# A transformer block on one core: three of the five low-half subtractions of each MLP computed on GpSimd instead of VectorE

## The chip, the cores and the metric

The program runs on one core of one Trainium2 chip. The metric is device time in microseconds (us) from start to end of the program, lower is better; the median of several runs counts. TensorE is called PE in the profile, VectorE DVE, ScalarE ACT, GpSimd POOL, and SyncE SP.

## What is computed

One block of a diffusion transformer over 8 sequences of 256 tokens with 288 features, 16 heads of 18, and an MLP of 1152, everything in float32:

```python
mod = swish(c) @ w_mod + b_mod                       # shift, scale and gate for attention and MLP
xn  = ln(x) * (1 + sc_msa) + sh_msa
q, k, v = split(xn @ w_qkv + b_qkv)                  # (8, 16 heads, 256, 18)
q, k = ln(q, g_q), ln(k, g_k)
attn = softmax(q @ k.T * 18 ** -0.5)
x   = x + g_msa * ((attn @ v) @ w_proj + b_proj)
xn2 = ln(x) * (1 + sc_mlp) + sh_mlp
h   = gelu(xn2 @ w1 + b1)
x   = x + g_mlp * (h @ w2 + b2)
```

## The kernel before

**Split matmuls.** To keep float32 accuracy at the speed of the rounded type fp32r, each matmul operand is held as a high half (the value rounded to fp32r) and a low half (the value minus its high half), and a product is the sum high times high, high times low, low times high. For the activations of the MLP, ScalarE writes the gelu twice, once in float32 (`hidden`, line 778, listed as `arena`) and once rounded (`hid_hi`, same line), and `split_hidden` (line 1041) subtracts the two into `hid_lo`.

**The MLP in five parts.** The 1152 hidden features of one sequence are nine tiles of 128. Parts 0 to 3 take two tiles (512 columns, since a tile has 256 tokens), part 4 one (256 columns). Part i goes through `up(m, i)` on PE (line 249), `gelu(m, i)` on ScalarE (line 778), `split_hidden(m, i)` (line 1041) and `down(m, i)` on PE (line 532). Two buffers alternate, so a split must also wait until `down` of the part two before has read its buffer.

**Passes.** The program is eight passes, p = 0 to 7: passes 0, 1, 6 and 7 are written out, passes 2 to 5 are one loop. Pass p computes attention of sequence p, the projections of sequence p+1 (queries, keys, values and their normalisation), and the MLP of sequence p-1. The MLP of sequence 7 comes after the last pass, alone. Each engine has its own program, written out by hand in `body`, and the engines meet only at semaphores. On each engine the instructions run in the order of its program.

**What stands around the splits.** In the second half of a pass PE does, in order: `down(0)`, `up(2)`, `stack_transpose(0)`, `down(1)`, `up(3)`, `stack_transpose(1)`, `down(2)`, `up(4)`, `stack_transpose(2)`, `ln_transpose(1, p)`, `down(3)`, `stack_transpose(3)`; `down(4)` follows in the next pass behind the first scores. `stack_transpose(q, n)` (line 457) is eight transposes: four of queries, which land in one PSUM bank, and four of keys, which land in another. The keys' bank must have been emptied first by `k_read(q, n-1)` on VectorE (line 986). `ln_transpose(1, p)` (line 433) turns the normalised rows `z` that VectorE writes in `normalise(1, p)` (lines 879 and 880, two instructions for each of two tiles). `normalise` needs the reciprocal root from GpSimd: `ln_power` (line 334) for the attention's layer norm of sequence p+2 (`ln_rstd_qkv`) and the MLP's of sequence p (`ln_rstd_mlp`). In VectorE's program `k_read(p+1, 1)` stands behind `normalise(1, p)`.

**GpSimd** has little to do: in each pass `copy_mod` (line 343, 6 columns), `qk_gain` for two tiles (line 370), a reciprocal root by Newton steps (`qk_rsqrt`, lines 352 to 362), two `ln_power` and another `copy_mod`. In the setup it also computes low halves of weights (lines 380 to 385), with the same subtraction as `split_hidden`.

Of the kernel before, what the change touches and what calls it, by code (L numbers as in the profile page):

```python
# [30 lines left out]
ALU = mybir.AluOpType  # L31
# [3 lines left out]
SEQS, SEQ, H = 8, 256, 288  # L35
# [6 lines left out]
FT = MLP // P  # L42
MU = (FT + 1) // 2
# [21 lines left out]
def dit_block(nc, x, condT, w_mod, b_mod, w_qkv, b_qkv, g_q, g_k, w_proj, b_proj, w1, b1, w2, b2,  # L65
# [4 lines left out]
    with ExitStack() as ctx:  # L70
# [3 lines left out]
        def sem(name):  # L74
            return ctx.enter_context(nc.semaphore(name))
# [29 lines left out]
        hidden = raw_mod[:, 0:2, 3 * H:3 * H + 2 * SEQ]  # L105
# [22 lines left out]
        hid_hi = sb("hid_hi", [P, 2, 2 * SEQ], F32R)  # L128
# [89 lines left out]
        s_proj, s_pg, s_x2 = sem("proj_done"), sem("proj_gated"), sem("x2_ready")  # L218
        s_x2c = sem("x2_handed_on")
        s_up, s_gelu = sem("mlp_up_done"), sem("gelu_done")  # L220
        s_hs, s_down = sem("hidden_split"), sem("mlp_down_done")
        s_yg, s_y, s_out = sem("mlp_gated"), sem("y_ready"), sem("y_stored")

        s_ms, s_mx = sem("shift_scores_done"), sem("shift_maxima_done")
# [4 lines left out]
        def passes(engine, body):  # L229

            body(0, True, True, False, False)
            body(1, True, True, True, False)
            with engine.Fori(2, SEQS - 2) as p:
                body(p, True, True, True, True)
            body(SEQS - 2, False, True, True, True)
            body(SEQS - 1, False, False, True, True)


        def dense(pe, dst, hi, lo, tail, cols, act_moves):

# [80 lines left out]
        @block.gpsimd  # L323
        def _(pool):
            nc.gpsimd.memset(ident[:, :], 0.0).then_inc(s_ident0, 1)
            nc.gpsimd.memset(three_halves[:, :], 1.5)
            nc.gpsimd.memset(minus_half[:, :], -0.5).then_inc(s_const, 1)
            pool.wait_ge(s_ident0, 1)
            nc.gpsimd.affine_select(out=ident[:, :], in_=ident[:, :], compare_op=ALU.not_equal, fill=1.0, base=0,
                                    pattern=[[-1, P]], channel_multiplier=1).then_inc(s_ident, 1)  # L330

            def power(s_in, s_result, dst, src, n):
                pool.wait_ge(s_in, n)
                nc.gpsimd.tensor_tensor(dst, src, minus_half[:, 0:src.shape[1]], ALU.pow).then_inc(s_result, 1)

            def ln_power(which, n):
                power(s_var[which], s_rstd[which], ln_rstd[which][:, :], ln_var[which][:, :], n + 1)

            def copy_mod(which, n):

                pool.wait_ge(s_mod, 2)
                pool.wait_ge(s_xv[which], 3 * n)
                nc.gpsimd.tensor_copy(mod_cur[which][:, :, :], mod_all[:, 2 * which:2 * which + 2, :, n]).then_inc(s_modc[which], 1)

            def qk_rsqrt(q):


                steps = (q - 1) * RSQRT_STEPS
                var, r = qk_var[:, 1, :], qk_rstd[:, 1, :]
                pool.wait_ge(s_qvar, q * TILES + 2)  # L350
                pool.wait_ge(s_qkn, q * TILES)
                nc.gpsimd.tensor_tensor(qk_half[:, :], var, minus_half[:, :], ALU.mult)
                nc.gpsimd.tensor_scalar(r.bitcast(I32), var.bitcast(I32), -0.5, RSQRT_MAGIC, ALU.mult, ALU.add).then_inc(s_newton, 1)
                for i in range(3):
                    pool.wait_ge(s_newton, steps + 4 * i + 1)
                    nc.gpsimd.tensor_tensor(qk_square[:, :], r, r, ALU.mult).then_inc(s_newton, 1)
                    pool.wait_ge(s_newton, steps + 4 * i + 2)
                    nc.gpsimd.tensor_tensor(qk_square[:, :], qk_square[:, :], qk_half[:, :], ALU.mult).then_inc(s_newton, 1)
                    pool.wait_ge(s_newton, steps + 4 * i + 3)
                    nc.gpsimd.tensor_tensor(qk_square[:, :], qk_square[:, :], three_halves[:, :], ALU.add).then_inc(s_newton, 1)  # L360
                    pool.wait_ge(s_newton, steps + 4 * i + 4)
                    last = nc.gpsimd.tensor_tensor(r, r, qk_square[:, :], ALU.mult)
                    if i < 2:
                        last.then_inc(s_newton, 1)
                last.then_inc(s_qrstd, 1)

            def qk_gain(q, t):
                n = q * TILES + t
                pool.wait_ge(s_qkn, n + 1)
                nc.gpsimd.tensor_tensor(  # L370
                    q_gained[:, t, :].rearrange("p (h d) -> p h d", d=HD),
                    qk_norm[:, t, 0:H].rearrange("p (h d) -> p h d", d=HD),
                    gain[:, :].rearrange("p (o d) -> p o d", o=1).broadcast_to((P, NH, HD)), ALU.mult).then_inc(s_qg, 1)

            pool.wait_ge(s_const, 2)
            ln_power(0, 0)

            proj, mlp, low = slice(W_PROJ, W_PROJ + H), slice(W_1, W_1 + MLP), slice(2 * TAIL, STACK)
            pool.wait_ge(s_projhi, 1)
            nc.gpsimd.tensor_tensor(w_lo[:, :, proj], raw_w[:, 0:2, proj], w_hi[:, :, proj], ALU.subtract).then_inc(s_low, 1)  # L380
            pool.wait_ge(s_low, 1)
            nc.gpsimd.tensor_tensor(w_tail[low, proj], raw_w[low, 2, proj], w_tail[low, proj], ALU.subtract).then_inc(s_wproj, 1)
            pool.wait_ge(s_wproj, 1)
            pool.wait_ge(s_w1hi, 1)
            nc.gpsimd.tensor_tensor(w_lo[:, :, mlp], raw_w[:, 0:2, mlp], w_hi[:, :, mlp], ALU.subtract).then_inc(s_w1, 1)
            pool.wait_ge(s_gain, 1)
            for t in range(TILES):
                qk_gain(0, t)
            ln_power(0, 1)

            def body(p, further, more, prev, older):
                if more:
                    copy_mod(0, p + 1)
                    qk_gain(p + 1, 0)
                    qk_rsqrt(p + 1)
                    qk_gain(p + 1, 1)
                if further:
                    ln_power(0, p + 2)
                ln_power(1, p)
                copy_mod(1, p)  # L400

            passes(pool, body)


        @block.tensor
        def _(pe):
# [115 lines left out]
                last.then_inc(s_up, 1)  # L522

            def down(m, i):
                pe.wait_ge(s_hs, MU * m + i + 1)
                for t in range(TILES):
                    if i == 0:
                        nc.tensor.matmul(psum[:, t, 0:H], ones_r[:, :], b2_rows[:, :], start=True, stop=False)  # L528
                    for f in unit_tiles(i):
                        tok = slice((f % 2) * SEQ + t * P, (f % 2) * SEQ + (t + 1) * P)  # L530
                        for n, (a, w) in enumerate(((hid_hi, w2_hi), (hid_hi, w2_lo), (hid_lo, w2_hi))):
                            last = nc.tensor.matmul(psum[:, t, 0:H], a[:, i % 2, tok], w[:, f, :],  # L532
                                                    start=False, stop=(f == FT - 1 and n == 2))
                last.then_inc(s_down, 1)
# [171 lines left out]
        def _(act):  # L706
# [65 lines left out]
            def gelu(m, i):  # L772
                n = SEQ * len(range(2 * i, min(2 * i + 2, FT)))
                act.wait_ge(s_up, MU * m + i + 1)
                act.wait_ge(s_hs, MU * m + i - 1 if i >= 2 else MU * m)
                act.wait_ge(s_down, MU * m + i - 1 if i >= 2 else MU * m)
                for dst in (hidden, hid_hi):
                    last = nc.scalar.activation(dst[:, i % 2, 0:n], psum[:, hidden_bank[i % 2], 0:n], ACT.Gelu_apprx_tanh)  # L778
                last.then_inc(s_gelu, 1)
# [69 lines left out]
        def _(dve):  # L849
# [185 lines left out]
                nc.vector.tensor_tensor(x2[:, t, :], x2[:, t, :], x_res[:, t, :], ALU.add).then_inc(s_x2, 1)  # L1035

            def split_hidden(m, i):
                n = SEQ * len(range(2 * i, min(2 * i + 2, FT)))
                dve.wait_ge(s_gelu, MU * m + i + 1)
                dve.wait_ge(s_down, MU * m + i - 1 if i >= 2 else MU * m)  # L1040
                nc.vector.tensor_tensor(hid_lo[:, i % 2, 0:n], hidden[:, i % 2, 0:n], hid_hi[:, i % 2, 0:n],  # L1041
                                        ALU.subtract).then_inc(s_hs, 1)

            def gate_y(m):
# [114 lines left out]
            def body(p, further, more, prev, older):  # L1159
# [56 lines left out]
                dve.wait_ge(s_x2, p * TILES + TILES)  # L1216
                ln_statistics(1, p, x2)
                ln_variance(*([(0, p + 2)] if further else []), (1, p))
                if prev:
                    split_hidden(p - 1, 2)  # L1220
                if more:
                    k_read(p + 1, 0)
                    qk_low(p + 1, 1)
# [3 lines left out]
                normalise(1, p, x2)  # L1227
                if more:
                    k_read(p + 1, 1)
                if prev:  # L1230
                    split_hidden(p - 1, 3)
                if prev:
                    split_hidden(p - 1, 4)
                if more:
                    k_read(p + 1, 2)
                if further:
# [10 lines left out]
            gate_y(last - 1)  # L1247
            finish_y(last - 1)
            hand_on(last)
            for i in range(MU):  # L1250
                split_hidden(last, i)
            gate_y(last)
            finish_y(last)
# [23 lines left out]
```

## Time and profile before

| | us |
|---|---|
| median of 3 runs | 366.93 |
| lowest, highest run | 365.09, 366.98 |
| span of the profiled execution (first to last instruction) | 362.6 |
| one pass of the loop, from one `down(0)` to the next | 36.56 |
| PE busy in such a pass | 36.33 |
| DVE busy in such a pass | 31.12 |
| POOL busy in such a pass | 8.51 |

The page gives no whole time of the profiled execution beside its span; the median of the runs stands 4.3 us above the span, and this is what lies around it (start and end of the program). The page shows for each engine the busy time, and the timeline shows start and duration of every instruction, counted from the start of the span. All times of day below are of this count. The loop's passes repeat to a few hundredths of a microsecond, so one of them, pass 4, with its second half from 219.8 to 235.6 us, stands for all.

### The profile page before, as it was taken

How to read it: one execution, taken by the hardware profiler on the slowest of the kernel's cores; microseconds unless marked ns; L12 is line 12 of the kernel's file. 1: busy time of each engine (PE TensorE's matmuls, PEld its weight loads, DVE VectorE, ACT ScalarE, POOL GpSimd, SP SyncE). 2: the span in 40 equal slices, each digit the busy share in tenths (PEclk: the TensorE clock that was granted, in tenths of full speed). 3: DMA queues.
4: the chain of work that ended last, by engine and by line, in shares of the span. 5: the costliest groups of instructions: out<-in, count | busy, mean ns of one | idle time of the engine just before them, and what ended most of it. 6: DMA issues, size and time to landing. Idle time of an engine off the chain costs nothing.

```text
span 362.6 us, 8201 instructions
## 1 busy us (share of the span) xinstructions
PE 319.7 (88%) x2796; PEld 281.6 (78%) x2796; DVE 275.5 (76%) x776; ACT 201.0 (55%) x326; POOL 71.3 (20%) x156
## 2 busy tenths in 40 slices
PE   0879169937999999999999999999999999879895
PEld 0878056826699969995999599959995999469895
DVE  7696985777789788879887988798879876535522
ACT  1056238335666865686567656774777477733331
POOL 1026010061017001700071007100710071000000
PEclk9999758976999999999999999999999999987999
DMA  6990002001200220012001200120101010100010
GB/s 164 259 343 32 1 3 83 2 0 36 65 3 1 61 74 3 0 59 73 0 0 47 83 0 0 32 98 0 49 0 52 2 49 3 52 2 0 0 51 33
DMA packets 12510, 16.43 MB, mean 45 GB/s; under 512 B 1490, under 2 KB 11190, under 8 KB 12483
## 3 DMA queue, kind: packets, MB, share of 16 engines
q1 hardware_dynamic: 12482, 16.08, 15.2%
q8 instruction: 16, 0.26, 0.3%
q14 instruction: 12, 0.09, 0.1%
HBM read 13.69 MB, written 2.38 MB: 44 GB/s over the span
## 4 chain that ended last, share of the span: by engine, by line
PE 69%; DVE 3%; issue 2%; ACT 1%; DVEq 0%; ACTq 0%
PE psum L249 30%; PE psum L532 16%; PE psum L489 7%; PE psum L476 5%; PE psum L457 4%; PE psum L433 2%; PE psum L647 2%; PE psum L502 2%; DVE arena L1049 1%; PE psum L528 1%; ACT arena L722 0%; DVE xs_lo_mlp L914 0%; ACT arena L763 0%; PE psum L503 0%; DVE arena L1011 0%
## 5 line engine op out<-in xcount | busy, mean ns | idle before, releaser
L763 ACT ACTIVATE arena<-psum 128x1024 f32<-128x1024 f32 x64 | 61.7, 1024 | 9.0 <-PE psum L476 8.2
L778 ACT ACTIVATE arena<-psum 128x512 f32<-128x512 f32 (+1 forms) x40 | 22.1, 553 | 50.3 <-PE psum L249 50.2
L370 POOL TENSOR_TENSOR arena<-arena,gain 128x288 f32<-128x288 f32 x16 | 12.2, 761 | 192.0 <-DVE arena L967 192.0
L1041 DVE TENSOR_TENSOR hid_lo<-arena,hid_hi 128x512 fp32r<-128x512 f32 (+1 forms) x40 | 25.7, 643 | 30.0 <-ACT hid_hi L778 30.0
L457 PE MATMUL psum<-ident_r,qk_stack 128*128 128x128 f32 x256 | 29.8, 264 | 17.9 <-DVE qk_stack L978 12.0
L532 PE MATMUL psum<-w_hi,hid_hi 128*128 128x288 f32 x144 | 44.9, 312 | 0.0
L532 PE MATMUL psum<-w_lo,hid_hi 128*128 128x288 f32 x144 | 42.8, 297 | 0.0
L457 PEld LDWEIGHTS psum<-ident_r,qk_stack 128*128 128x128 f32 x256 | 27.1, 150 | 20.2 <-ACT gate_rows L801 8.4
L532 PE MATMUL psum<-w_hi,hid_lo 128*128 128x288 f32 x144 | 42.7, 297 | 0.0
L489 PE MATMUL psum<-arena,v_ext 128*32 128x256 f32 x512 | 34.5, 387 | 0.3 <-ACT arena L763 0.3
L476 PE MATMUL psum<-qT,kT 55*128 55x256 f32 x256 | 29.4, 330 | 2.7 <-DVE arena L1049 1.4
L249 PE MATMUL psum<-xs_hi_mlp,w_hi 128*128 128x256 f32 x144 | 29.5, 286 | 1.6 <-DVE xs_tail_mlp L917 1.6
L476 PEld LDWEIGHTS psum<-qT,kT 55*128 55x128 f32 x256 | 19.3, 193 | 14.9 <-issue 9.6
L249 PE MATMUL psum<-xs_lo_mlp,w_hi 128*128 128x256 f32 x144 | 28.9, 282 | 0.0
L249 PE MATMUL psum<-xs_hi_mlp,w_lo 128*128 128x256 f32 x144 | 28.6, 280 | 0.0
L730 ACT ACTIVATE arena<-psum 128x576 f32<-128x576 f32 x16 | 10.4, 649 | 32.9 <-PE psum L249 32.9
L532 PEld LDWEIGHTS psum<-w_hi,hid_hi 128*128 128x128 f32 x144 | 27.6, 191 | 0.8
L532 PEld LDWEIGHTS psum<-w_lo,hid_hi 128*128 128x128 f32 x144 | 27.5, 191 | 0.0
L744 ACT ACTIVATE qk_stack<-arena 128x576 fp32r<-128x576 f32 x32 | 21.3, 691 | 11.2 <-DVE arena L967 10.5
L532 PEld LDWEIGHTS psum<-w_hi,hid_lo 128*128 128x128 f32 x144 | 27.4, 190 | 0.0
L249 PE MATMUL psum<-w_hi,xs_hi_qkv 128*128 128x288 f32 x96 | 23.7, 329 | 1.4 <-DVE w_lo L1130 1.4
L249 PEld LDWEIGHTS psum<-xs_hi_mlp,w_hi 128*128 128x128 f32 x144 | 22.6, 189 | 2.3 <-DVE xs_tail_mlp L917 2.3
(142 smaller groups left out, 793.2 us busy)
## 6 DMA issues: line engine op xcount, KB each, us to landing
x_ln<-in_x SPq DMA_DIRECT2D x8, 288.0 KB, 2.9
arena<-in_x SPq DMA_DIRECT2D x8, 288.0 KB, 3.0
out<-arena SPq DMA_DIRECT2D x8, 288.0 KB, 2.2
arena<-in_w_mod SPq DMA_DIRECT2D x1, 1296.0 KB, 12.5
arena<-in_w SPq DMA_DIRECT2D x1, 1296.0 KB
arena<-in_w SPq DMA_DIRECT2D x1, 1152.0 KB
arena<-gate_scratch SPq DMA_DIRECT2D x8, 144.0 KB, 3.5
gate<-gate_scratch SPq DMA_DIRECT2D x8, 144.0 KB, 3.0
```

What stands on the lines that cost most here:

```text
L249: last = nc.tensor.matmul(dst, lhsT, rhs, start=(n == 0), stop=(n == len(terms) - 1))
L370: nc.gpsimd.tensor_tensor(q_gained[:, t, :].rearrange("p (h d) -> p h d", d=HD), qk_norm[:, t, 0:H].rearrange("p (h d) -> p h d", d=HD), g ...
L433: last = nc.tensor.transpose(psum[0:rows, ln_bank(which, n)[j], t * P:(t + 1) * P], z[:, t, j * P:j * P + rows], ident[:, :])
L457: last = nc.tensor.transpose(psum[:, 6 + c, k * P:(k + 1) * P].bitcast(F32R), qk_stack[:, t, c, 2 * u:2 * u + 2, :].rearrange("p h r -> p ...
L476: last = nc.tensor.matmul(psum[:, two + j, kt * SEQ:(kt + 1) * SEQ], kT[rows, u, kt * P:(kt + 1) * P], qT[rows, u, :], start=True, stop=True)
L489: last = nc.tensor.matmul(psum[32 * c:32 * c + 32, 4 + g % 2, 0:SEQ], v_ext[:, kt, 4 * g + c, :], prob[:, u % 4, j * 2 * SEQ + kt * SEQ:j ...
L532: last = nc.tensor.matmul(psum[:, t, 0:H], a[:, i % 2, tok], w[:, f, :], start=False, stop=(f == FT - 1 and n == 2))
L730: nc.scalar.activation(squares[:, t, :].rearrange("p (c n) -> p c n", c=2), psum[:, 3 * t:3 * t + 2, 0:H], ACT.Square).then_inc(s_sq, 1)
L744: nc.scalar.activation(qk_stack[:, t, c, :, 0:SHIFT].rearrange("p h (r d) -> p h r d", r=3)[:, :, places, :], src.rearrange("p (h o d) -> ...
L763: nc.scalar.activation(prob[:, u % 4, :].rearrange("p (c n) -> p c n", c=2), psum[:, score_bank(u):score_bank(u) + 2, :], ACT.Exp).then_in ...
L778: last = nc.scalar.activation(dst[:, i % 2, 0:n], psum[:, hidden_bank[i % 2], 0:n], ACT.Gelu_apprx_tanh)
L1041: nc.vector.tensor_tensor(hid_lo[:, i % 2, 0:n], hidden[:, i % 2, 0:n], hid_hi[:, i % 2, 0:n], ALU.subtract).then_inc(s_hs, 1)
```

## The change

Parts 0 and 1 of each MLP are still split on VectorE. Parts 2, 3 and 4 are split on GpSimd, with a semaphore of their own (`s_hs_late`), and `down` and `gelu` wait for whichever of the two semaphores counts their part. In GpSimd's program split 2 stands behind `qk_gain(p+1, 1)` and ahead of the two `ln_power`; splits 3 and 4 stand behind `copy_mod(1, p)`, at the end of the pass. The three splits of the last MLP stand at the end of GpSimd's program.

```diff
+        def splits_done(m, i):
+            return (s_hs, 2 * m + i + 1) if i < 2 else (s_hs_late, (MU - 2) * m + i - 1)
...
 # GpSimd
+            def split_hidden(m, i):
+                n = hidden_part(i)
+                pool.wait_ge(s_gelu, MU * m + i + 1)
+                pool.wait_ge(s_down, MU * m + i - 1)
+                nc.gpsimd.tensor_tensor(hid_lo[:, i % 2, 0:n], hidden[:, i % 2, 0:n], hid_hi[:, i % 2, 0:n],
+                                        ALU.subtract).then_inc(s_hs_late, 1)
+
             def body(p, further, more, prev, older):
                 if more:
                     copy_mod(0, p + 1)
                     qk_gain(p + 1, 0)
                     qk_rsqrt(p + 1)
                     qk_gain(p + 1, 1)
+                if prev:
+                    split_hidden(p - 1, 2)
                 if further:
                     ln_power(0, p + 2)
                 ln_power(1, p)
                 copy_mod(1, p)
+                if prev:
+                    split_hidden(p - 1, 3)
+                    split_hidden(p - 1, 4)
 
             passes(pool, body)
+            for i in range(2, MU):
+                split_hidden(SEQS - 1, i)
...
 # TensorE, down
-                pe.wait_ge(s_hs, MU * m + i + 1)
+                pe.wait_ge(*splits_done(m, i))
...
 # ScalarE, gelu
-                act.wait_ge(s_hs, MU * m + i - 1 if i >= 2 else MU * m)
+                if i >= 2:
+                    act.wait_ge(*splits_done(m, i - 2))
+                else:
+                    act.wait_ge(s_hs_late, (MU - 2) * m)
...
 # VectorE, body
                 ln_variance(*([(0, p + 2)] if further else []), (1, p))
-                if prev:
-                    split_hidden(p - 1, 2)
                 if more:
                     k_read(p + 1, 0)
                     qk_low(p + 1, 1)
...
                 normalise(1, p, x2)
                 if more:
                     k_read(p + 1, 1)
-                if prev:
-                    split_hidden(p - 1, 3)
-                if prev:
-                    split_hidden(p - 1, 4)
                 if more:
                     k_read(p + 1, 2)
...
 # VectorE, last MLP
-            for i in range(MU):
+            for i in range(2):
                 split_hidden(last, i)
```

On GpSimd, in the second half of a loop pass, before the change (what stands in brackets is the semaphore that is waited for; `arena<-arena,gain` is `qk_gain(p+1, 1)`):

```order
L370 TENSOR_TENSOR arena<-arena,gain 128x288 [waits qk_normalised]
L333 REGISTER_ALU
L334 TENSOR_TENSOR ln_rstd_qkv<-ln_var_qkv,minus_half 128x2 [waits ln_variance_qkv]
L334 TENSOR_TENSOR ln_rstd_mlp<-ln_var_mlp,minus_half 128x2 [waits ln_variance_mlp]
```

and with it, to the end of the pass:

```order
L377 TENSOR_TENSOR arena<-arena,gain 128x288 [waits qk_normalised]
L400 ISA
L401 REGISTER_ALU [waits gelu_done]
L402 TENSOR_TENSOR hid_lo<-arena,hid_hi 128x512 [waits mlp_down_done]
L340 REGISTER_ALU
L341 TENSOR_TENSOR ln_rstd_qkv<-ln_var_qkv,minus_half 128x2 [waits ln_variance_qkv]
L341 TENSOR_TENSOR ln_rstd_mlp<-ln_var_mlp,minus_half 128x2 [waits ln_variance_mlp]
L349 REGISTER_ALU [waits mod_columns_ready]
L350 ISA [waits x_modulated_mlp]
L350 COPY mod_cur_mlp<-mod_all 128x6
L404 REGISTER_ALU
```

Both reciprocal roots now stand behind a subtraction of 512 columns. On VectorE, at the same place, before the change, from the last variance to the second key copy:

```order
L872 TENSOR_SCALAR ln_var_mlp<-ln_mv_mlp 128x2 [waits ln_aggregated_mlp]
L1041 TENSOR_TENSOR hid_lo<-arena,hid_hi 128x512 [waits mlp_down_done,gelu_done]
L986 CAST kT<-psum 128x4x128 [waits scores_done,k_stack_transposed]
L978 TENSOR_TENSOR qk_stack<-arena,qk_stack 128x16x18 [waits qk_rounded]
L978 TENSOR_TENSOR qk_stack<-arena,qk_stack 128x16x18
L879 TENSOR_SCALAR z<-arena,ln_mv_mlp,ln_rstd_mlp 128x288 [waits ln_rstd_mlp,z_transposed_qkv]
L880 TENSOR_SCALAR z<-arena,ln_mv_mlp,ln_rstd_mlp 128x64
L879 TENSOR_SCALAR z<-arena,ln_mv_mlp,ln_rstd_mlp 128x288
L880 TENSOR_SCALAR z<-arena,ln_mv_mlp,ln_rstd_mlp 128x64
L986 CAST kT<-psum 128x4x128 [waits scores_done,k_stack_transposed]
```

and with it:

```order
L896 TENSOR_SCALAR ln_var_mlp<-ln_mv_mlp 128x2 [waits ln_aggregated_mlp]
L1010 CAST kT<-psum 128x4x128 [waits scores_done,k_stack_transposed]
L1002 TENSOR_TENSOR qk_stack<-arena,qk_stack 128x16x18 [waits qk_rounded]
L1002 TENSOR_TENSOR qk_stack<-arena,qk_stack 128x16x18
L903 TENSOR_SCALAR z<-arena,ln_mv_mlp,ln_rstd_mlp 128x288 [waits ln_rstd_mlp,z_transposed_qkv]
L904 TENSOR_SCALAR z<-arena,ln_mv_mlp,ln_rstd_mlp 128x64
L903 TENSOR_SCALAR z<-arena,ln_mv_mlp,ln_rstd_mlp 128x288
L904 TENSOR_SCALAR z<-arena,ln_mv_mlp,ln_rstd_mlp 128x64
L1010 CAST kT<-psum 128x4x128 [waits scores_done,k_stack_transposed] x2
```

The split is gone from between the variance and the first key copy, and the two that stood between the second and the third key copy are gone too; nothing else on VectorE moved.

## Rows read from the trace of the kernel before

**Rows 1.** The page: busy time, share of the span and instructions of each engine.

```profile
PE 319.7 (88%) x2796; PEld 281.6 (78%) x2796; DVE 275.5 (76%) x776; ACT 201.0 (55%) x326; POOL 71.3 (20%) x156
```

**Rows 2.** Busy time by stretch: start:end, length, busy of each engine, granted clock, DMA.

```profile
183.31:219.87 36.56, 36.33 (x335) 32.27 (x335) 31.12 (x91) 24.15 (x41) 8.51 (x21) 1.00 0.11 32
```

**Rows 3.** Timeline of PE, pass 4: start, duration, line, output<-inputs, shapes, count.

```profile
227.69 0.37 PE L532 MATMUL psum<-w_hi,hid_hi 128*128 128x288 f32 x1
...
230.18 0.79 PE L457 MATMUL psum<-ident_r,qk_stack 128*128 128x128 f32 x8
230.80 0.84 PE L433 MATMUL psum<-ident,z 128*128 128x128 f32 x6
231.40 0.38 PE L532 MATMUL psum<-w_hi,hid_hi 128*128 128x288 f32 x1
```

**Rows 4.** Timeline of DVE, pass 4.

```profile
225.78 0.69 DVE L1041 TENSOR_TENSOR hid_lo<-arena,hid_hi 128x512 fp32r<-128x512 f32 x1
226.39 0.68 DVE L986 CAST kT<-psum 128x512 fp32r<-128x512 f32 x1
226.99 0.82 DVE L978 TENSOR_TENSOR qk_stack<-arena,qk_stack 128x288 fp32r<-128x288 f32 x2
227.73 0.42 DVE L879 TENSOR_SCALAR z<-arena,ln_mv_mlp,ln_rstd_mlp 128x288 f32<-128x288 f32 x1
228.07 0.30 DVE L880 TENSOR_SCALAR z<-arena,ln_mv_mlp,ln_rstd_mlp 128x64 f32<-128x64 f32 x1
...
228.86 0.67 DVE L986 CAST kT<-psum 128x512 fp32r<-128x512 f32 x1
```

**Rows 5.** Timeline of ACT, pass 4: the rounded gelu of parts 2 and 3.

```profile
223.77 0.59 ACT L778 ACTIVATE hid_hi<-psum 128x512 fp32r<-128x512 f32 x1
...
227.75 0.59 ACT L778 ACTIVATE hid_hi<-psum 128x512 fp32r<-128x512 f32 x1
```

**Rows 6.** Timeline of POOL, pass 4.

```profile
224.59 0.77 POOL L370 TENSOR_TENSOR arena<-arena,gain 128x288 f32<-128x288 f32 x1 [0.94 <-DVE arena L967]
...
226.38 0.69 POOL L334 TENSOR_TENSOR ln_rstd_mlp<-ln_var_mlp,minus_half 128x2 f32<-128x2 f32 x1
227.02 0.47 POOL L343 COPY mod_cur_mlp<-mod_all 128x6 f32 x1
```

**Rows 7.** Lines 370 and 917 (durations ns min/median/max), and the setup's timeline at 21.6 us.

```profile
L370 POOL TENSOR_TENSOR arena<-arena,gain x16: 750/761/768, 42.5 to 297.4; 128x288 f32<-128x288 f32 x16
...
L917 DVE TENSOR_TENSOR xs_tail_qkv<-xv_qkv,xs_tail_qkv x8: 415/415/1521, 21.8 to 277.3; 32x256 fp32r<-32x256 f32 x8
...
21.59 1.44 POOL L380 TENSOR_TENSOR w_lo<-arena,w_hi 128x576 fp32r<-128x576 f32 x1 [12.12 <-ACT w_tail L786]
21.79 1.52 DVE L917 TENSOR_TENSOR xs_tail_qkv<-xv_qkv,xs_tail_qkv 32x256 fp32r<-32x256 f32 x1
```

**Rows 8.** Line 935 (durations ns min/median/max), and the timeline at 42.5 us.

```profile
L935 DVE TENSOR_SCALAR qk_var<-qk_sum x16: 180/181/235, 39.0 to 290.4; 128x32 f32<-128x32 f32 x16
...
42.48 0.75 POOL L370 TENSOR_TENSOR arena<-arena,gain 128x288 f32<-128x288 f32 x1 [7.29 <-DVE arena L967]
...
43.03 0.23 DVE L935 TENSOR_SCALAR qk_var<-qk_sum 128x32 f32<-128x32 f32 x1
```

**Rows 9.** Timeline of POOL and of DVE, pass 1: power and normalisation.

```profile
117.25 0.99 POOL L334 TENSOR_TENSOR ln_rstd_mlp<-ln_var_mlp,minus_half 128x2 f32<-128x2 f32 x1
...
118.35 0.43 DVE L879 TENSOR_SCALAR z<-arena,ln_mv_mlp,ln_rstd_mlp 128x288 f32<-128x288 f32 x1 [0.29 <-POOL ln_rstd_mlp L334]
```

**Rows 10.** Timeline of DVE and of PE, pass 6 (one of eight matmuls is not recorded).

```profile
301.63 0.68 DVE L986 CAST kT<-psum 128x512 fp32r<-128x512 f32 x1
...
303.03 0.70 PE L457 MATMUL psum<-ident_r,qk_stack 128*128 128x128 f32 x7
```

**Rows 11.** Timeline of ACT and of PE, last MLP, part 3.

```profile
354.16 0.59 ACT L778 ACTIVATE hid_hi<-psum 128x512 fp32r<-128x512 f32 x1
...
355.89 0.30 PE L532 MATMUL psum<-w_hi,hid_hi 128*128 128x288 f32 x1
```

More of the change, by code:

```diff
@@ L220, in dit_block @@
         s_up, s_gelu = sem("mlp_up_done"), sem("gelu_done")
-        s_hs, s_down = sem("hidden_split"), sem("mlp_down_done")
+        s_hs, s_hs_late, s_down = sem("hidden_split"), sem("late_hidden_split"), sem("mlp_down_done")
         s_yg, s_y, s_out = sem("mlp_gated"), sem("y_ready"), sem("y_stored")
@@ L238, in passes, with hidden_part @@
             body(SEQS - 1, False, False, True, True)
+        def splits_done(m, i):
+            return (s_hs, 2 * m + i + 1) if i < 2 else (s_hs_late, (MU - 2) * m + i - 1)
+        def hidden_part(i):
+            return SEQ * len(range(2 * i, min(2 * i + 2, FT)))
         def dense(pe, dst, hi, lo, tail, cols, act_moves):
@@ L1037, in split_hidden @@
             def split_hidden(m, i):
-                n = SEQ * len(range(2 * i, min(2 * i + 2, FT)))
+                n = hidden_part(i)
                 dve.wait_ge(s_gelu, MU * m + i + 1)
-                dve.wait_ge(s_down, MU * m + i - 1 if i >= 2 else MU * m)
-                nc.vector.tensor_tensor(hid_lo[:, i % 2, 0:n], hidden[:, i % 2, 0:n], hid_hi[:, i % 2, 0:n],
+                dve.wait_ge(s_down, MU * m)
+                nc.vector.tensor_tensor(hid_lo[:, i, 0:n], hidden[:, i, 0:n], hid_hi[:, i, 0:n],
                                         ALU.subtract).then_inc(s_hs, 1)
```

## The prediction, made before the changed kernel ran

> **What bounds the kernel now.** I read the page first, for the busy times: PE is busy for 319.7 of 362.6 us, DVE for 275.5, POOL for 71.3 [rows 1]. Then the busy time by stretch, for one pass of the loop: PE is busy for 36.33 of 36.56 us, at a granted clock of 1.00, and DVE for 31.12 [rows 2]. So a pass is as long as PE's work, and the idle that anything could give back is 0.23 us a pass. Emptying DVE can't shorten a pass by more than that. What the change can do is make PE wait, so I went to the timelines, engine by engine, and wrote down when PE needs each thing that the moved splits touch, and when it is there.
>
> In pass 4 PE needs the low half of part 2 at 227.69, the second key copy at the keys' half of the third stack transpose, `z` at 230.80 and the low half of part 3 at 231.40 [rows 3]. The stack transpose starts at 230.18, and its queries' half goes first and takes four of the eight starts up to 230.80, so the keys are wanted at about 230.50. The second key copy was there at 228.86 + 0.67 = 229.53 [rows 4], 0.97 us early. It stands behind the four instructions of the normalisation, which ran from 227.73.
>
> **What is removed.** VectorE loses three instructions a pass, two of 512 columns at 0.69 us [rows 4] and one of 256, some 1.8 us. Worth nothing: DVE isn't the bound, and it will wait for GpSimd instead.
>
> **What a split costs on GpSimd.** No 512-column subtraction is in the trace. Bounds are 0.76 us (288 columns) and 1.44 us (576 columns) [rows 7]. Between them a straight line gives 1.29 us; I take 1.25, since the 576-column row is the same subtraction and started while VectorE still read two operands. Part 4, with 256 columns, is 0.7 us, near the 288-column row.
>
> **What it does to the other engine.** At 21.59 GpSimd starts its 576 columns, at 21.79 VectorE starts a subtraction that takes 0.415 us elsewhere and took 1.52 here, ending at 23.31 [rows 7]. It was held until about 23.31 - 0.42 = 22.90, that is until 0.13 us before GpSimd's end at 23.03. So a VectorE instruction with two SBUF operands stands still while a GpSimd one reads. For VectorE instructions with one operand there is one thin row: line 935 takes 0.181 us in the median and 0.235 at its longest, and the longest is the one at 43.03, under a GpSimd instruction that ends at 42.48 + 0.75 = 43.23 [rows 8], whose hold would end 0.13 earlier, at 43.10. The delay of 0.05 fits that. The normalisation is of this kind, and its two lengths say that it moves two elements in the time of one: 0.42 - 0.30 = 0.12 us for 224 columns is 0.5 ns a column [rows 4]. I take it that it is held too.
>
> The Trainium skill, page "SBUF — State Buffer", section "Who interferes with whom", goes further than that thin row: a VectorE `tensor_scalar` in a two-port mode and a GpSimd instruction exclude each other, and the one that starts first keeps the ports for its whole length. By that rule the normalisation is held for one whole split; by the thin row taken alone, only a delay of 0.05 us is shown, and the sum would be the first rival's.
>
> **Split 2 and the chain behind it.** GpSimd's gain ends at 224.59 + 0.77 = 225.36 [rows 6], the gelu of part 2 was ready at 224.36 [rows 5]. With 0.1 us for the step, as GpSimd to VectorE takes in pass 1 [rows 9] (117.25 + 0.99 = 118.24, next start at 118.35), split 2 runs from 225.46 to 226.71. PE wants it at 227.69: no stall. But the two powers stood here, the second ending at 226.38 + 0.69 = 227.07 [rows 6], and they now come behind it: first at about 226.8, held for 0.1 by the low halves of the keys (line 978, which themselves waited for split 2), then 0.69 each, so the second ends at about 228.25. The normalisation starts at 228.36 instead of 227.73 [rows 4], 0.63 late. The second key copy would end at 229.53 + 0.63 = 230.16, still 0.34 ahead of 230.50. So far nothing on PE.
>
> **Split 3 on top of it.** The gelu of part 3 is ready at 227.75 + 0.59 = 228.34 [rows 5]. GpSimd has behind the power only the copy of 6 columns, 0.47 us in this pass [rows 6], where it overlaps line 978, and less without that. Split 3 starts at about 228.45, after the first and before the second of the normalisation's four instructions (due at 228.36 + 0.34 = 228.70). It keeps the ports until 228.45 + 1.25 - 0.13 = 229.57, so the other three are 0.87 late. The second key copy ends at 230.16 + 0.87 = 231.03, and with 0.11 for the semaphore PE goes on at 231.15 instead of 230.50: a stall of 0.65 us. `z` itself is there at about 230.4, ahead of 230.80, and split 3 at 229.7, ahead of 231.40. Split 4 follows its gelu with nothing on it for another 3 us.
>
> PE is the bound, so the stall stays: every other engine's work of the next pass starts from PE's. It falls in each pass with all the parts: 1 to 5, five times 0.65 = 3.25 us. In pass 6 one power is absent, so the chain there starts no later than before; held by 0.95 its key copy ends at 301.63 + 0.68 + 0.95 = 303.26, and the keys are wanted some 0.3 after 303.03 [rows 10]. On the edge: I count 0. Pass 7 has no key copies.
>
> **The last MLP.** Nothing hides it. The gelu of part 3 ends at 354.16 + 0.59 = 354.75, PE took it up at 355.89 [rows 11]. On GpSimd split 3 ends at 354.8 + 1.25 = 356.05, with the semaphore 356.15: 0.25 us late, to the end. Part 4 then has its own slack.
>
> **Sum.** 362.6 + 3.25 + 0.25 = 366.1 us of span, and 4.3 around it: 370.4 us, 0.95% over the median of 366.93.
>
> **The rivals.**
>
> *The normalisation isn't held (or wins the ports).* Then split 3 runs beside it, the second key copy is there at 230.16 and PE never waits in the loop. Only the last MLP's 0.25 is left: 367.2 us, no measurable change. For it: only a 0.05 us delay is on record for a one-operand VectorE instruction, and the slack of 0.34 covers errors of the chain up to that. Against it: the row fits a full hold. It decides at the point where the hold is under 0.34 us.
>
> *A split is dearer or cheaper than 1.25.* With 1.44 us for 512 columns, the upper bound, split 2 and split 3 each add 0.19, the stall is 1.03, pass 6 adds 0.25 and the last MLP costs 0.45: 5.15 + 0.25 + 0.45 = 5.9, 372.8 us. With 0.76, the lower bound, the chain is 0.49 shorter and the hold too: the key copy ends at 230.05 and nothing stalls, which is 367.0 at most and joins the first rival.
>
> *DVE's relief is worth something.* The ceiling is PE's idle of 0.23 us in passes 1 to 6 [rows 2], which PE spends waiting for VectorE's gate products; at most 1.4 us, 365.5 us, and only if these come earlier, though they wait for PE's `down(4)`. I see no way for it.
>
> **How the numbers follow.** The held normalisation with 0.65 a pass: 0.55. Not held, or the stall absorbed: 0.27. Dearer: 0.14. Faster: 0.04. The likeliest gives 370.4, with its own range of 369.2 to 371.6 for 0.4 to 0.9 us a pass. The range for 8 in 10 goes from the first rival to the dear one: 366.7 to 372.6. A measurement of this kernel can tell 0.5%, which is 1.8 us, from no change: the line of "slower" is 368.8. From the cases: faster 0.04, same 0.28, slower 0.68.
>
> **What would show it.** In the changed profile: subtractions of 1.25 us on GpSimd; the MLP normalisation (0.42 and 0.30 us an instruction) with one of its four instructions at over 1.1 us in passes 1 to 5; the second key copy ending about 1.5 us later against PE; PE idle for some 0.65 us in front of the keys' half of the third stack transpose, released by VectorE's key copy; loop passes of 37.2 us instead of 36.56. Wrong would be: four undisturbed normalisation instructions beside a running split, passes of 36.6 us, or a stall in front of `down(2)` or `down(3)`, which would mean that a split takes over 2 us. A loop pass under 36.5 us would refute the statement on what bounds it.

## The result, and the profile after

The changed kernel took 370.92 us in the median of 4 runs (367.58 to 372.21), the kernel before 366.95 in the same comparison (365.09 to 366.98). The ratio is 1.0118 with a 95% interval of 1.0063 to 1.0173. Run again beside other kernels it took 369.22 us (6 runs) against 366.08, a ratio of 1.0100 (1.0043 to 1.0158). So it is slower by about 1%, where 370.4 us had been forecast.

The page of the changed kernel, whose execution took 372.07 us with a span of 370.3, has this line for the busy times; it answers to [rows 1]:

```profile
PE 324.4 (88%) x2796; PEld 282.3 (76%) x2796; DVE 274.8 (74%) x752; ACT 201.7 (54%) x326; POOL 94.7 (26%) x180
```

VectorE lost 24 instructions but only 0.7 us of busy time, though 24 subtractions of 0.42 to 0.69 us had gone. GpSimd gained 23 us. One loop pass, from one `down(0)` to the next, in the busy time by stretch (start:end, length, then busy time of PE, PEld, DVE, ACT and POOL, granted clock, DMA share, GB/s), to be held against [rows 2]:

```profile
226.32:263.62 37.30, 36.54 (x336) 32.35 (x335) 31.57 (x88) 24.19 (x41) 11.42 (x24) 1.00 0.11 32
```

The pass is 0.75 us longer, at the same clock, and VectorE is busier than before (31.57 against 31.12 us) with three instructions fewer. That is the first sign of a hold, by which I mean that an instruction of one engine has started but stands still until one of the other engine is done: a held instruction counts as busy. (`ln_power`, the reciprocal roots on GpSimd, are called the powers from here on.)

**Where the time is.** The timeline of DVE of the changed kernel, in the pass that answers to [rows 4] (add 6.75 us to the old times; line 896 is the old 872, 903 and 904 are 879 and 880, 1010 is 986, 1002 is 978):

```profile
232.25 1.12 DVE L896 TENSOR_SCALAR ln_var_qkv<-ln_mv_qkv 128x2 f32<-128x2 f32 x1
233.29 0.15 DVE L896 TENSOR_SCALAR ln_var_mlp<-ln_mv_mlp 128x2 f32<-128x2 f32 x1
233.36 0.68 DVE L1010 CAST kT<-psum 128x512 fp32r<-128x512 f32 x1
233.96 0.81 DVE L1002 TENSOR_TENSOR qk_stack<-arena,qk_stack 128x288 fp32r<-128x288 f32 x2
235.06 0.43 DVE L903 TENSOR_SCALAR z<-arena,ln_mv_mlp,ln_rstd_mlp 128x288 f32<-128x288 f32 x1 [0.29 <-POOL ln_rstd_mlp L341]
235.41 1.31 DVE L904 TENSOR_SCALAR z<-arena,ln_mv_mlp,ln_rstd_mlp 128x64 f32<-128x64 f32 x1
236.63 0.42 DVE L903 TENSOR_SCALAR z<-arena,ln_mv_mlp,ln_rstd_mlp 128x288 f32<-128x288 f32 x1
236.97 0.30 DVE L904 TENSOR_SCALAR z<-arena,ln_mv_mlp,ln_rstd_mlp 128x64 f32<-128x64 f32 x1
237.20 0.68 DVE L1010 CAST kT<-psum 128x512 fp32r<-128x512 f32 x1
238.50 0.69 DVE L1010 CAST kT<-psum 128x512 fp32r<-128x512 f32 x1 [0.62 <-PE psum L478]
```

and of POOL, answering to [rows 6]:

```profile
231.34 0.76 POOL L377 TENSOR_TENSOR arena<-arena,gain 128x288 f32<-128x288 f32 x1 [0.94 <-DVE arena L991]
232.06 1.28 POOL L402 TENSOR_TENSOR hid_lo<-arena,hid_hi 128x512 fp32r<-128x512 f32 x1
233.45 0.70 POOL L341 TENSOR_TENSOR ln_rstd_qkv<-ln_var_qkv,minus_half 128x2 f32<-128x2 f32 x1
234.12 0.84 POOL L341 TENSOR_TENSOR ln_rstd_mlp<-ln_var_mlp,minus_half 128x2 f32<-128x2 f32 x1
234.90 0.19 POOL L350 COPY mod_cur_mlp<-mod_all 128x6 f32 x1
235.37 1.29 POOL L402 TENSOR_TENSOR hid_lo<-arena,hid_hi 128x512 fp32r<-128x512 f32 x1 [0.28 <-ACT hid_hi L802]
238.01 0.75 POOL L402 TENSOR_TENSOR hid_lo<-arena,hid_hi 128x256 fp32r<-128x256 f32 x1 [1.34 <-ACT hid_hi L802]
```

Put side by side: split 2 starts at 232.06, and the variance of two columns that starts at 232.25 takes 1.12 us instead of 0.14. Split 3 starts at 235.37, and the 64-column instruction of the normalisation that starts 0.04 later takes 1.31 instead of 0.30; it ends at 236.72, 0.06 behind the split. The key copy behind it ends at 237.20 + 0.68 = 237.88, and this is what PE then waited for:

```profile
237.93 0.53 PE L478 MATMUL psum<-ident_r,qk_stack 128*128 128x128 f32 x4 [0.53 <-DVE kT L1010]
```

Counted from the start of `down(0)`, every block of PE in this pass stands where it stood before, to 0.02 us, up to the third stack transpose; from there on every block is 0.74 or 0.75 us later, to the end of the pass. There is one stall, and it is this one. The powers and the splits cost PE nothing of their own: `down(2)` and `down(3)` did not wait.

**Why the two profiled spans are 7.7 us apart and the medians only 4.0.** The executions on record take 1.8 us more than their spans, and not the 4.3 us that were taken for the start and end of the program ahead of the result: runs of the kernel before with a span of 362.6 took 364.4 us, so its profiled execution was about 2.5 us faster than its median, while that of the changed kernel (372.07) was 1.1 slower than its own. TensorE was at its lower level (1.2 of 2.4 GHz) for parts of each execution, and where those stretches lie differs between executions. Busy time by stretch, ahead of pass 1's `down(0)`, in passes 1 to 5, pass 6, pass 7 with the start of the last MLP, and the rest. Before:

```profile
75.00:109.89 34.89, 27.22 (x242) 22.52 (x243) 27.21 (x82) 18.98 (x31) 8.26 (x23) 0.85 0.09 27
109.89:292.43 182.54, 181.56 (x1668) 161.35 (x1667) 155.64 (x451) 120.77 (x201) 42.87 (x101) 1.00 0.10 31
292.43:328.34 35.91, 31.80 (x287) 27.71 (x286) 20.97 (x57) 22.10 (x37) 5.68 (x13) 0.94 0.09 26
328.34:346.63 18.29, 17.00 (x127) 16.60 (x126) 10.45 (x27) 5.57 (x12) 0.83 (x2) 0.94 0.05 19
346.63:362.60 15.97, 11.81 (x91) 11.58 (x91) 4.06 (x8) 3.62 (x8) 0.00 (x0) 0.96 0.08 26
```

After:

```profile
75.00:114.17 39.17, 31.47 (x243) 24.62 (x243) 27.71 (x83) 19.57 (x32) 8.52 (x24) 0.74 0.09 24
114.17:300.67 186.50, 182.73 (x1668) 161.81 (x1666) 158.06 (x436) 121.04 (x201) 57.06 (x116) 1.00 0.11 31
300.67:336.49 35.82, 30.56 (x287) 26.12 (x285) 20.95 (x53) 22.03 (x37) 8.34 (x16) 1.00 0.09 27
336.49:353.87 17.38, 16.10 (x125) 15.70 (x126) 9.08 (x25) 5.75 (x13) 4.12 (x5) 1.00 0.07 20
353.87:370.30 16.43, 12.04 (x91) 11.61 (x91) 2.25 (x5) 3.64 (x8) 3.31 (x3) 0.96 0.08 24
```

The first 4.28 us lie before any moved split runs, at a granted clock of 0.74 against 0.85. Passes 1 to 5 lose 186.50 - 182.54 = 3.96. In pass 6 and pass 7 the kernel before had a stretch at the lower level (0.94 and 0.94) that the changed kernel had not (1.00 and 1.00): together these two are 1.00 shorter although pass 6 holds a new stall of 0.33. The end is 0.4 longer (0.46 in these rows, whose last bound is the rounded span). 4.28 + 3.96 - 1.00 + 0.4 = 7.6. Eight of the ten profiled programs are the same up to `down(0)` of pass 1 (all but the two that move the key copy), and it started anywhere from 109.65 to 114.22 us; the comparison over several runs is what counts.

### The profile page after: what moved, and what is told of

Read it like the earlier page. It is cut to its first block, busy times and chain, and to the rows that moved or that the text cites. A ratio compares the mean times of both kernels' runs of the same rounds, so it can differ in the third digit from the quotient of the medians.

```text
span 370.3 us, 8233 instructions
## 1 busy us (share of the span) xinstructions
PE 324.4 (88%) x2796; PEld 282.3 (76%) x2796; DVE 274.8 (74%) x752; ACT 201.7 (54%) x326; POOL 94.7 (26%) x180
## 4 chain that ended last, share of the span: by engine, by line
PE 39%; issue 23%; DVE 17%; POOL 9%; SPq 5%; ACT 3%; DMA 2%; POOLq 0%; DVEq 0%; ACTq 0%
PE psum L256 13%; PE psum L553 7%; PE psum L510 7%; PE psum L497 5%; PE psum L478 2%; SPq L284 2%; PE psum L454 2%; DMA gate<-in_b 2%; POOL qk_square L365 2%; DVE qk_sum L955 1%; DVE arena L991 1%; POOL qk_square L363 1%; POOL qk_rstd L369 1%; DVE kT L1010 1%; POOL qk_square L367 1%
## 5 line engine op out<-in xcount | busy, mean ns | idle before, releaser
L478 PE MATMUL psum<-ident_r,qk_stack 128*128 128x128 f32 x256 | 31.0, 265 | 20.4 <-DVE qk_stack L1002 11.4
L402 POOL TENSOR_TENSOR hid_lo<-arena,hid_hi 128x512 fp32r<-128x512 f32 (+1 forms) x24 | 26.6, 1109 | 54.6 <-ACT hid_hi L802 54.5
L510 PE MATMUL psum<-arena,v_ext 128*32 128x256 f32 x512 | 37.0, 410 | 0.3 <-ACT arena L784 0.3
L497 PE MATMUL psum<-qT,kT 55*128 55x256 f32 x256 | 31.2, 348 | 2.8 <-DVE arena L1073 1.4
L497 PEld LDWEIGHTS psum<-qT,kT 55*128 55x128 f32 x256 | 20.8, 209 | 16.3 <-issue 10.6
L1010 DVE CAST kT<-psum 128x512 fp32r<-128x512 f32 x32 | 21.9, 683 | 5.5 <-PE psum L478 5.5
```

The lines of the kernel that those rows point to most:

```text
L402: nc.gpsimd.tensor_tensor(hid_lo[:, i % 2, 0:n], hidden[:, i % 2, 0:n], hid_hi[:, i % 2, 0:n], ALU.subtract).then_inc(s_hs_late, 1)
L478: last = nc.tensor.transpose(psum[:, 6 + c, k * P:(k + 1) * P].bitcast(F32R), qk_stack[:, t, c, 2 * u:2 * u + 2, :].rearrange("p h r -> p ...
L497: last = nc.tensor.matmul(psum[:, two + j, kt * SEQ:(kt + 1) * SEQ], kT[rows, u, kt * P:(kt + 1) * P], qT[rows, u, :], start=True, stop=True)
L510: last = nc.tensor.matmul(psum[32 * c:32 * c + 32, 4 + g % 2, 0:SEQ], v_ext[:, kt, 4 * g + c, :], prob[:, u % 4, j * 2 * SEQ + kt * SEQ:j ...
L1010: nc.vector.tensor_copy(kT[:, 4 * i:4 * i + 4, t * P:(t + 1) * P], psum[:, 7, :].rearrange("p (u n) -> p u n", u=4)).then_inc(s_kT, 1)
```

## The experiments

All kernels below are the changed kernel with one edit; where splits change engine, the counts of their semaphores follow. "Pass" is a pass in the profile, from `down(0)` to `down(0)`, and the passes of the loop given are 2 to 4: 36.56 us before and 37.30 to 37.41 after. (Pass 5, whose stretch ends in pass 6, is about 0.25 shorter in every kernel.) "End" is from `down(0)` of the last MLP to the end of the span, 16.0 us before and 16.4 after. Passes 1 to 5 had a granted clock of 1.00 in every profile, and the end took either 16.0 or 16.4 us although its clock varied from 0.93 to 0.97, so these two decide; the ratio to the kernel before stands beside them.

### The changed kernel once more

> The changed kernel once more, beside the runs below. Theory A (five or six stalls of 0.75 to 0.88 us in front of the keys' half of a stack transpose, and 0.4 us in the last MLP): loop passes of 37.3 to 37.4 us, 4.7 us in all, 1.0 to 1.4% over the kernel before. A rival by which part of the 7.7 us between the two profiled spans belongs to the change and not to a stretch of TensorE at half clock ahead of pass 1: down(0) of pass 1 again later than 114.0 us.

Passes of 37.29 to 37.32 us in the loop, 37.44 in pass 1, end 16.4, ratio 1.0100 (1.0043 to 1.0158). `down(0)` of pass 1 started at 112.3, between the kernel before (109.9) and the first execution of this one (114.2), in a program that is the same up to there; with only split 2 moved it started at 109.65. So this part is not the change.

### Only split 2 on GpSimd

```diff
 # GpSimd body
                 if prev:
                     split_hidden(p - 1, 2)
...
-                if prev:
-                    split_hidden(p - 1, 3)
-                    split_hidden(p - 1, 4)
 # VectorE body, behind k_read(p + 1, 1)
+                if prev:
+                    split_hidden(p - 1, 3)
+                    split_hidden(p - 1, 4)
```

> Only split 2 on GpSimd; parts 0, 1, 3 and 4 stay on VectorE at their old places, in the last MLP too. Theory A (the normalisation is held by split 3, and the key copy behind it stalls PE): split 2 still puts the powers some 0.6 us later and holds the small variance instruction, but nothing holds the normalisation, and its 0.97 us of slack covers the lateness: loop passes of 36.6 us, span as before (362 to 364 us, by the clock). Rival B (it is the powers' place behind split 2 that makes the key copy late): loop passes stay at about 37.3 us and the time 0.8 to 1.1% over the kernel before.

Passes 36.53 to 36.60 us, end 16.0, ratio 0.9976 (0.9941 to 1.0012). The powers are as late as in the changed kernel, and PE doesn't notice. That kills the theory that their place behind split 2 costs anything by itself. The variance is still held (line 892 is the variance, columns as on the page):

```profile
L892 DVE TENSOR_SCALAR ln_var_qkv<-ln_mv_qkv 128x2 f32<-128x2 f32 x8 | 6.0, 756 | 0.1
```

0.76 us in the mean of 8 (1.11 to 1.12 in each of the five that stand under a split) instead of 0.14, without a cost: a hold costs where its victim's slack ends, not where it happens.

### Only splits 3 and 4 on GpSimd

```diff
 # GpSimd body, ahead of the powers
-                if prev:
-                    split_hidden(p - 1, 2)
 # VectorE body, behind ln_variance
+                if prev:
+                    split_hidden(p - 1, 2)
```

> Splits 3 and 4 on GpSimd, split 2 back on VectorE ahead of the first key copy. Theory A: the powers are on time, the normalisation starts at its old time, three of its four instructions or two of them are held until split 3 ends; the old slack of 0.97 us is nearly eaten by a hold of 0.9 to 1.0, so PE waits between 0 and 0.15 us: loop passes of 36.6 to 36.7 us. The last MLP still costs 0.3. Rival B: passes of 36.56, with no instruction of the normalisation over 0.45 us. Rival C (the hand-over from GpSimd to PE itself is slow): passes above 36.9 with PE waiting in front of down(3).

Passes 36.70 to 36.73 us in the loop, end 16.4, ratio 1.0029 (0.9981 to 1.0077). The normalisation starts on time, but split 3 still lands on it, on its last instruction:

```profile
232.07 0.42 DVE L901 TENSOR_SCALAR z<-arena,ln_mv_mlp,ln_rstd_mlp 128x288 f32<-128x288 f32 x1
232.41 1.34 DVE L902 TENSOR_SCALAR z<-arena,ln_mv_mlp,ln_rstd_mlp 128x64 f32<-128x64 f32 x1
233.67 0.68 DVE L1008 CAST kT<-psum 128x512 fp32r<-128x512 f32 x1
```

A hold of 1.04 us against a slack of 0.97: 0.17 us a pass, close to the upper expectation. So neither part alone makes the stall. The late powers use up 0.6 us of the slack, the hold 1.0, and only together do they pass it by 0.75. (Pass 1 was 37.10 long in this execution. There the two powers took 1.24 and 0.99 us instead of 0.70, so the normalisation started 0.28 later than in pass 2, and it was held for 1.11: again lateness and hold together.)

### GpSimd waits for the normalisation before split 3

```diff
                 if prev:
+                    pool.wait_ge(s_z[1], p + 1)
                     split_hidden(p - 1, 3)
                     split_hidden(p - 1, 4)
```

> The changed kernel, but GpSimd waits for the end of the MLP normalisation before it starts split 3, so the two can't collide; split 2 stays ahead of the powers. Theory A: no instruction of the normalisation over 0.45 us, the key copy is back 0.3 us ahead of its need, split 3 starts 0.9 us later and still ends 0.5 us ahead of down(3): loop passes of 36.6 us instead of 37.3 to 37.4, the last MLP still 0.3 to 0.4 dearer. Rival B: the passes stay at 37.3, since the powers are still late.

Passes 36.53 to 36.59 us, end 16.4, ratio 0.9996 (0.9964 to 1.0027). With the same instructions on the same engines and only the meeting taken away, the stall is gone. DVE's timeline shows the four instructions of the normalisation, undisturbed, and the key copy:

```profile
266.98 0.43 DVE L904 TENSOR_SCALAR z<-arena,ln_mv_mlp,ln_rstd_mlp 128x288 f32<-128x288 f32 x1 [0.29 <-POOL ln_rstd_mlp L341]
267.32 0.31 DVE L905 TENSOR_SCALAR z<-arena,ln_mv_mlp,ln_rstd_mlp 128x64 f32<-128x64 f32 x1
267.55 0.42 DVE L904 TENSOR_SCALAR z<-arena,ln_mv_mlp,ln_rstd_mlp 128x288 f32<-128x288 f32 x1
267.89 0.31 DVE L905 TENSOR_SCALAR z<-arena,ln_mv_mlp,ln_rstd_mlp 128x64 f32<-128x64 f32 x1
268.11 0.68 DVE L1011 CAST kT<-psum 128x512 fp32r<-128x512 f32 x1
```

And split 3 in POOL's timeline:

```profile
268.44 1.28 POOL L402 TENSOR_TENSOR hid_lo<-arena,hid_hi 128x512 fp32r<-128x512 f32 x1 [1.42 <-PE psum L554]
```

The split starts 10.2 us after `down(0)` instead of 9.05, and still nobody waits for it. (The row names PE as the releaser, whose `down(2)` ended about then; by the program the split waits for `z`, which was done at 268.20, and for `down(1)`, done long before.)

### The second key copy ahead of the normalisation

```diff
 # VectorE body
+                if more:
+                    k_read(p + 1, 1)
                 normalise(1, p, x2)
-                if more:
-                    k_read(p + 1, 1)
```

> The changed kernel with the second key copy ahead of the MLP normalisation in VectorE's program. The hold stays. Theory A: a hold shows again on the normalisation (one instruction of over 1.0 us), but the key copy is no longer behind it; z is ready about when PE wants it (0.1 us either way): loop passes of 36.6 to 36.8 us. A rival by which the split itself slows PE or VectorE in general, wherever the key copy stands: passes stay at 37.3.

Passes 36.56 to 36.61 us, end 16.4, ratio 0.9972 (0.9929 to 1.0015). Here the hold stays, in DVE's timeline:

```profile
230.41 0.68 DVE L1010 CAST kT<-psum 128x512 fp32r<-128x512 f32 x1
231.01 0.41 DVE L903 TENSOR_SCALAR z<-arena,ln_mv_mlp,ln_rstd_mlp 128x288 f32<-128x288 f32 x1
231.35 1.27 DVE L904 TENSOR_SCALAR z<-arena,ln_mv_mlp,ln_rstd_mlp 128x64 f32<-128x64 f32 x1
```

With this the other half of the mechanism is shown: the hold alone is harmless, since `z` is wanted later than the keys. What costs is that the key copy, which has been ready to run, stands in the program behind the held instructions.

### Both powers ahead of split 2

```diff
-                if prev:
-                    split_hidden(p - 1, 2)
                 if further:
                     ln_power(0, p + 2)
                 ln_power(1, p)
+                if prev:
+                    split_hidden(p - 1, 2)
                 copy_mod(1, p)
```

> The changed kernel with both powers ahead of split 2 in GpSimd's program. The normalisation then starts at its old time and split 2 comes 1.4 us later: it begins about 7.6 us after down(0) starts and ends at 8.8 to 8.9, where down(2) wants it at 8.1. Theory A: PE waits 0.8 to 0.9 us in front of down(2), released by GpSimd, and the stall at the key copy is smaller or gone, since split 2 and split 3 hold the normalisation while PE is late anyway; loop passes between 37.3 and 37.6. If the order of the powers were the fault (rival B), the passes would fall to 36.6.

Passes 37.31 to 37.33 us in the loop, end 16.4, ratio 1.0146 (1.0085 to 1.0208). The stall has moved, as this row of PE's timeline shows:

```profile
235.23 0.40 PE L553 MATMUL psum<-w_hi,hid_hi 128*128 128x288 f32 x1 [0.59 <-POOL hid_lo L402]
```

`down(2)` starts 0.76 us late, since split 2 now ends late itself, and behind it the keys come in time although split 2 and split 3 each hold one instruction of the normalisation, 1.38 and 1.40 us long. This order trades one wait for another.

### The last MLP's splits on VectorE

```diff
 # VectorE, last MLP
-            for i in range(2):
+            for i in range(MU):
                 split_hidden(last, i)
 # GpSimd
-            for i in range(2, MU):
-                split_hidden(SEQS - 1, i)
```

> The changed kernel with the five splits of the last MLP back on VectorE; the loop as changed. Theory A: the loop keeps its stalls (37.3 to 37.4 us a pass), and from down(0) of the last MLP to the end it takes 16.0 us instead of 16.4: 0.4 us less than the changed kernel, still about 1.1% over the kernel before. Rival: the 16.4 stays, since it comes from something else than split 3 and 4 being 0.6 us longer on GpSimd.

Loop passes 37.30 to 37.43, end 16.0: the 0.4 us are the splits' own length where nothing covers them. The ratio was 1.0048 (1.0011 to 1.0085), less than I had expected (1.1%): seven of its ten runs had a mean granted clock of 0.961 or 0.962 and took 367.0 to 367.4 us; the other three, at 0.951 and 0.952, took 369.4 to 370.6. The whole time of a few runs is a poor witness for 0.4 us here, and the end of the profile a good one.

### Both remedies: a version that might beat both kernels

The key copy ahead of the normalisation, and the last MLP's splits on VectorE.

> Both remedies: the second key copy ahead of the normalisation in every pass, and the last MLP's splits on VectorE. Theory A: passes of 36.6 us, 16.0 us from down(0) of the last MLP to the end: the time of the kernel before within 0.3%. It can't be clearly under it, since PE is busy for all but 0.23 us of a pass. Rival (VectorE's relief of 1.8 us a pass is worth something once the stall is gone): passes under 36.5 us and over 0.5% faster.

Passes 36.56 to 36.60 us, end 16.0, 366.33 us in the median of 12 runs against 366.08, ratio 1.0007 (0.9968 to 1.0045). The whole loss is gone and nothing is won. PE is busy for 36.35 of 36.59 us of a pass, as before; the 1.8 us a pass that VectorE is relieved of have no taker.

## Why the prediction was right, and where a size was off

**The bound.** That a pass is PE's work and that relief of VectorE is worth at most 0.23 us a pass held: no version ran one of the passes 1 to 4 under 36.5 us (from pass 5 to pass 6 it was 36.3 in the kernel before and in every version without a stall).

**Nothing to be gained, three splits of 1.25 and 0.7 us.** They took 1.28 to 1.30 and 0.73 to 0.75.

**The chain behind split 2.** The second power was forecast to end 8.68 us after `down(0)` (228.25) and ended at 8.64; the normalisation was forecast for 8.79 and started at 8.74. The step missed that the variance instruction would be held too. That put the first key copy and the low halves 0.2 us later than in the kernel before, and the wait for the power covered it.

**The hold by split 3.** It was forecast as 0.87 us and was 1.01 (1.31 against 0.30). The key copy was to be taken up by PE 11.58 us after `down(0)`; it was at 11.61. What was mis-sized is the term of the stall, 0.65 us: it was 0.75 in passes 3, 4 and 5 and 0.86 to 0.88 in passes 1 and 2 (in the repetition in pass 1 alone). Of the 0.10 in pass 4 the late restart explains 0.03 (the hold was 0.14 longer than forecast, but the normalisation started 0.05 earlier and PE went on 0.05 us after the key copy, not 0.11); the rest lies in when PE wanted the keys and in how the four transposes run after a wait (the layer norm's transposes follow 0.37 us after the restart, by the row of 237.93 and PE's next block at 238.30), which I had taken from the undisturbed pass. Pass 1 loses more because split 3 found its gelu done and started 8.84 us after `down(0)`, not 9.05; it held the first instruction of the normalisation, by 1.13 us, as these rows of DVE's and POOL's timelines show, and PE went on at 11.74:

```profile
122.92 1.55 DVE L903 TENSOR_SCALAR z<-arena,ln_mv_mlp,ln_rstd_mlp 128x288 f32<-128x288 f32 x1 [0.30 <-POOL ln_rstd_mlp L341]
123.01 1.30 POOL L402 TENSOR_TENSOR hid_lo<-arena,hid_hi 128x512 fp32r<-128x512 f32 x1
```

In pass 2 PE went on at 11.61, as in pass 4, and took 0.48 us for the four transposes, which it did not in the repetition; why is open.

**Pass 6**, which I put on the edge and counted as 0, lost 0.33 us. Its split held a 288-column instruction, 1.45 us long, that is by 1.03 where 0.95 was assumed. And the step that the chain starts no later than before was wrong: the variance, held here too, took 1.00 us instead of 0.17, no wait for a power covered it, and the normalisation started 0.22 later (8.29 us after `down(0)`, against 8.07).

**The last MLP** was forecast as 0.25 and cost 0.4: part 3 starts 0.28 later at PE, and from its first matmul to its fourth it takes 0.50 us instead of 0.40, a term that the sum did not have. Part 4 adds nothing.

**The sum.** The terms make 3.96 + 0.33 + 0.4 = 4.7 us against the 3.5 of the forecast. The median moved by 4.0 and, in the repetition, by 3.1. That the forecast of 370.4 came so near the measured 370.92 is in part luck: stalls that were sized too small and a gain by the clock that was left out nearly cancel. The 4.3 us around the span is wrong as a reading (it is 1.8, the rest is the fast profiled execution), but it does no harm, as 362.6 + 4.3 is the median, to which the 3.5 is added.

The step that the sum lacked is the clock's: the lower level of pass 6 and 7, which the kernel before had and the changed one did not, gives back 1.3 us (0.42 in pass 6, where a stall of 0.33 and a length 0.09 shorter meet, and 0.91 behind it). The runs are compatible with this: the changed kernel's took 367.5 to 368.3 us at a mean clock of 0.961, 369.8 at 0.956, 370.2 and 370.9 at 0.952, 372 at 0.948, and the kernel before, beside them, mostly 364.1 to 364.6 at 0.951, 366.4 to 367.5 at 0.942, 368.9 to 369.5 at 0.938. If the three groups are paired in their order, that is 3 to 4 us, at 0.01 more clock; the pairing is a choice of mine.

Across the kernels, passes 6 and 7 together took 54.17 to 54.27 us in the five without a stall (clock 0.93 to 0.95) and 53.20, 53.26 and 53.44 in the changed kernel, its repetition and the one with the powers first (clock 1.00 in both passes). But the kernel with the last MLP's splits on VectorE, with the same stalls in passes 1 to 6, was at the lower level there for a part (0.97 and 0.96) and took 53.87, and the one with splits 3 and 4 alone, with a stall of 0.17 a pass, 53.60 at the same clocks. So the size of the gain is not fixed by the stalls, and that it follows from them at all is argued, not shown: no run set the clock.

**The rivals.** The normalisation that isn't held fell by the row of 1.31 us and by the run that took the meeting away. The dearer split fell by 1.28 to 1.30. The relief that is worth something fell by the version with both remedies. The Trainium skill, page "SBUF — State Buffer", section "Who interferes with whom", says that the one that starts first keeps the shared ports for its whole length. In pass 4 the trace agrees: splits of 1.28 and 1.29 us, and holds of 0.98 for the variance and 1.01 for the normalisation, whose instructions start behind the split by the record. Pass 1 differs: there VectorE's instruction starts 0.09 us ahead of the split (122.92 against 123.01) and is held all the same, by 1.13 (1.12 in the kernel's repetition). So the order of two recorded starts that lie within 0.1 us does not tell which of the two is held. Over all passes the holds are 0.83 to 1.13 us.

## What to carry to other kernels

Moving elementwise work from VectorE to GpSimd is not free even where GpSimd is idle and the result is in time: ask which VectorE instructions run under it, and what stands behind them in VectorE's program. Look for the smallest victim as well, since an instruction of 0.14 us on two columns was held for a whole split. And if the bound is a third engine, count its idle first: here no place of the splits could have won more than 0.23 us a pass, and the best order only gave back what the change had lost.

## What the runs showed of the hardware that I had not expected

- A VectorE instruction with one SBUF operand and two columns is held like a large one: the variance took 1.12 us under a split that had started 0.19 before it, against 0.14.
- Not held was the key copy, which reads PSUM: it started at 238.50 in the middle of split 4 (238.01 to 238.76) and took its usual 0.69 us.
- It goes both ways: with the key copy first, split 3 on GpSimd, which started 0.10 us after the first instruction of the normalisation, took 1.47 us instead of 1.29, as this row of POOL's timeline shows. (In pass 1 of the changed kernel the same distance had the opposite outcome.)

```profile
231.11 1.47 POOL L402 TENSOR_TENSOR hid_lo<-arena,hid_hi 128x512 fp32r<-128x512 f32 x1 [0.29 <-ACT hid_hi L802]
```

- Among back-to-back VectorE instructions GpSimd gets in between two of them: with the powers first, split 2 (from 233.82) and split 3 (from 235.41) each held a different instruction of the same normalisation, the first and the third, as DVE's timeline shows.

```profile
233.96 1.38 DVE L903 TENSOR_SCALAR z<-arena,ln_mv_mlp,ln_rstd_mlp 128x288 f32<-128x288 f32 x1
235.49 1.40 DVE L903 TENSOR_SCALAR z<-arena,ln_mv_mlp,ln_rstd_mlp 128x288 f32<-128x288 f32 x1
```
